# Routing, one-hot products and dispatch of a mixture-of-experts layer in two halves of four row tiles, and the residual sum as an accumulating transfer

**Profile.** One profiled execution on the slowest core, in us unless ns is written; L12 is line 12 of the kernel. 1 busy time (PEld: TensorE's weight loads), 2 busy tenths in 40 slices (PEclk: granted clock), 3 DMA queues, 4 the chain that ended last, 5 costly groups with the idle time before them and its releaser, 6 DMA issues.

```text
span 724.5 us, 11467 instructions
## 1 busy us (share of the span) xinstructions
PE 667.6 (92%) x4111; PEld 518.1 (72%) x4111; DVE 443.6 (61%) x1039; ACT 290.1 (40%) x685; POOL 110.4 (15%) x114
## 2 busy tenths in 40 slices
PE   6978999999999998799769768899999999999997
PEld 2726767576775856679657657788888888888885
DVE  0057755655646465556777555786766667777763
ACT  0242422213132153442643314555555555555550
POOL 0021010120201100000204244111112121111110
PEclk9999999999999999999899869999999999999999
DMA  8969934426154200101400565988887888888834
GB/s 301 431 218 380 302 143 171 160 86 246 30 216 140 107 0 1 58 1 31 204 1 1 194 259 140 324 307 295 295 285 268 280 280 296 295 293 287 276 77 174
DMA packets 33048, 142.29 MB, mean 196 GB/s; under 512 B 9732, under 2 KB 11652, under 8 KB 26236
## 3 DMA queue, kind: packets, MB, share of 16 engines
q1 hardware_dynamic: 28860, 132.97, 50.5%
q0 software_dynamic: 4160, 8.94, 5.3%
HBM read 123.16 MB, written 18.95 MB: 196 GB/s over the span
## 4 chain that ended last, share of the span: by engine, by line
PE 50%; DVE 7%; ACT 2%; issue 2%; POOL 1%; DVEq 0%; POOLq 0%
PE bank L771 20%; PE bank L790 5%; PE bank L780 4%; PE bank L792 4%; PE bank L791 4%; PE bank L417 2%; PE bank L831 2%; PE bank L728 1%; PE bank L591 1%; PE bank L592 1%; PE bank L593 1%; DVE qbuf L1160 1%; ACT attnHi L1002 1%; DVE attnLo L1441 1%; DVE stats L1150 1%
## 5 line engine op out<-in xcount | busy, mean ns | idle before, releaser
L771 PE MATMUL bank<-scratch,stream 128*128 128x160 f32 x1024 | 145.0, 303 | 3.9 <-DVE scratch L1546 2.3
L771 PEld LDWEIGHTS bank<-scratch,stream 128*128 128x128 f32 x1024 | 142.6, 192 | 6.6 <-DVE scratch L1546 2.6
L1576 DVE TENSOR_TENSOR w2lo<-stream,w2hi 128x512 fp32r<-128x512 f32 x128 | 87.7, 685 | 38.6 <-ACT w2hi L1024 38.5
L1024 ACT ACTIVATE w2hi<-stream 128x512 fp32r<-128x512 f32 x128 | 77.1, 614 | 0.0
L790 PE MATMUL bank<-w2hi,h1hi 128*128 128x512 f32 x128 | 52.1, 407 | 0.4 <-ACT scratch L1030 0.4
L1133 POOL DMA_INDIRECT acc<-late,tokens x15 | 20.4, 1360 | 202.5 <-DVE late L1564 202.5
L1578 DVE TENSOR_TENSOR h1lo<-scratch,h1hi 128x128 fp32r<-128x128 f32 x128 | 37.4, 292 | 21.0 <-ACT h1hi L1032 21.0
L792 PE MATMUL bank<-w2hi,h1lo 128*128 128x512 f32 x128 | 50.1, 391 | 0.0
L791 PE MATMUL bank<-w2lo,h1hi 128*128 128x512 f32 x128 | 49.7, 388 | 0.0
L1067 POOL TENSOR_TENSOR rstd<-ve,mhalf 128x1 f32<-128x1 f32 x24 | 13.2, 549 | 220.5 <-DVE ve L1156 220.5
L1030 ACT ACTIVATE scratch<-bank 128x160 f32<-128x160 f32 x128 | 36.9, 288 | 24.5 <-PE bank L771 24.5
(11 more groups left out here) (237 smaller groups left out, 1245.4 us busy)
## 6 DMA issues: line engine op xcount, KB each, us to landing
stream<-w SPq DMA_DIRECT2D x32, 2048.0 KB, 8.3
stream<-ctx_tr SPq DMA_DIRECT2D x8, 2048.0 KB, 7.8
stream<-ctx_nat SPq DMA_DIRECT2D x8, 2048.0 KB, 7.8
dispatched<-stageB SPq DMA_DIRECT2D x1, 5120.0 KB, 29.6
late<-dispatched SPq DMA_DIRECT2D x15, 256.0 KB
stream<-wqkv SPq DMA_DIRECT2D x1, 3072.0 KB, 24.1
stage<-phi SPq DMA_DIRECT2D x8, 256.0 KB, 7.6
acc<-x_all SPq DMA_DIRECT2D x1, 2048.0 KB, 14.9
```

The source lines that it names most:

```text
L771: last = nc.tensor.matmul(bank[2 + f % 2][:, 0:CAP], W1[q][:, k, f * P:(f + 1) * P], bufT[q][:, k, :], start=(k == 0), stop=(k == DK - 1))
L1024: nc.scalar.activation(w2hi[:, f, :], W2[q][:, f, :], ACT.Copy).then_inc(s["m_w2hi"], 1)
L1576: v.tensor_tensor(w2lo[:, f, :], W2[q][:, f, :], w2hi[:, f, :].bitcast(F32), ALU.subtract).then_inc(s["m_w2lo"], 1)
```

**Timings so far.**

| What | Value |
| --- | --- |
| Time, median of 3 runs | 727.22 us (725.91 to 727.45) |
| Profiled execution, its own time | 726.74 us |
| Profiled execution, its span | 724.5 us |
| TensorE (PE) busy | 667.6 us (92%) |
| VectorE (DVE) busy | 443.6 us (61%) |
| ScalarE (ACT) busy | 290.1 us (40%) |
| GpSimd (POOL) busy | 110.4 us (15%) |
| Mean granted TensorE clock | 0.964 of full |

**Task.**

```python
hidden_after_attn = hidden_states + proj_out            # output projection
ln2 = _layernorm(hidden_after_attn, ln2_weight, ln2_bias).reshape(-1, H_)
probs = jax.nn.softmax(ln2 @ router_weight.T, axis=-1)
top_p, top_i = jax.lax.top_k(probs, 2)                  # 16 experts, 2 for each row
onehot = jax.nn.one_hot(top_i.reshape(-1), E, dtype=jnp.int32)
pos = (jnp.cumsum(onehot, axis=0) * onehot).sum(-1) - 1  # place in the expert's buffer
keep = pos < cap                                        # cap = 160
buf = buf.at[exp_idx, pos_c].add(ln2[tok] * keep)
h2 = einsum(gelu(einsum(buf, moe_w1)), moe_w2)          # 16 experts, 512 -> 1024 -> 512
moe_out = zeros.at[tok].add(h2[exp_idx, pos_c] * gate * keep)
return hidden_after_attn + moe_out                      # and x = x + all of this
```

**Modification.**

- The routing tables are made for tiles 0 to 3 and for tiles 4 to 7. VectorE does `shifted(0)` after tile 5 of the projection stage, `chosen_experts(0)` after tile 6, and `positions(0)` after tile 7; then the same three for the second half.
- TensorE runs the count of the first half ahead of the last transposes, and the one-hot products of tiles 0 to 2, the second count and the product of tile 3 behind the last logits. The products of tiles 4 to 7 follow. Each half has PSUM banks of its own for logits and counts (4 and 5, 6 and 7).
- GpSimd no longer adds into `x_all`. The old `x_all` is written to `acc` once the second block is done, and one GpSimd transfer with `accum_op=ALU.add` adds `z3_all` to it. Loads of dispatched rows and ScalarE's copies into `rows_out` wait for that transfer (`acc_sum`).
- The scatters of the first half follow the first half's table, and those of the second half the second.

```diff
+            sp.wait_ge(s["b_x2"], NT)
+            sp.dma_start(acc[0:ROWS, :].rearrange("(r p) d -> p r d", p=P), x_all[:, :, :]).then_inc(s["acc_in"], 16)
...
-            sp.wait_ge(s["e_acc"], NT)
-            sp.dma_start(acc[0:ROWS, :].rearrange("(r p) d -> p r d", p=P), x_all[:, :, :]).then_inc(s["acc_in"], 16)
+            sp.wait_ge(s["acc_sum"], 16)
             sp.wait_ge(s["scattered"], 16 * NT * TOPK)
...
-            for step in range(NT + 2):
+            def cumulate(h):
+
+                pe.wait_ge(s["r_tables"], 3 * h + 2)
+                lo, hi = HT * h, HT * h + HT
+                nc.tensor.matmul(bank[5 + 2 * h][:, lo * E:hi * E], tri16[:, :], both[:, lo * E:hi * E], start=True, stop=False)
+                for r in range(hi - 1):
+                    at = max(r + 1, lo)
+                    last = nc.tensor.matmul(bank[5 + 2 * h][:, at * E:hi * E], ones16[:, :],
+                                            both[:, r * E:(r + 1) * E].unsqueeze(1).broadcast_to([P, hi - at, E]),
+                                            start=False, stop=(r == hi - 2))
+                last.then_inc(s["r_cum"], 1)
+
+            def router(r):
+                wait(pe, "e_te", r + 1)
+                for k in range(DK):
+                    last = nc.tensor.matmul(bank[4 + 2 * (r // HT)][:, r * E:(r + 1) * E], z5T[r % 2][:, k * P:(k + 1) * P], WrT[:, k, :],
+                                            start=(k == 0), stop=(k == DK - 1))
+                last.then_inc(s["e_l"], 1)
+
+            def hot(r):
+                pe.wait_ge(s["r_hot"], r + 1)
+                for k in range(DK):
+                    last = nc.tensor.matmul(bank[k][:, 0:CAP], z5[:, r, k * P:(k + 1) * P], onehot0[:, r, :],
+                                            start=(r == 0), stop=(r == NT - 1))
+                return last
+
+            for step in range(NT + 1):
                 if step < NT:
                     r = step
                     wait(pe, "e_h", r - 1)
@@ -728,29 +756,17 @@
                             last = nc.tensor.matmul(bank[r % 2][:, :], rows[:, j, r * P:(r + 1) * P], weights[:, j, :],
                                                     start=(part == 0 and j == 0), stop=(part == 2 and j == REP - 1))
                     last.then_inc(s["e_p"], 1)
+                if step == NT:
+                    cumulate(0)
                 if 1 <= step <= NT:
                     r = step - 1
                     wait(pe, "ln_e_z", r + 1)
                     wait(pe, "e_te", r - 1)
                     transposes(bank[2 + r % 2], z5[:, r, :]).then_inc(s["e_t"], 1)
                 if step >= 2:
-                    r = step - 2
-                    wait(pe, "e_te", r + 1)
-                    for k in range(DK):
-                        last = nc.tensor.matmul(bank[4][:, r * E:(r + 1) * E], z5T[r % 2][:, k * P:(k + 1) * P], WrT[:, k, :],
-                                                start=(k == 0), stop=(k == DK - 1))
-                    last.then_inc(s["e_l"], 1)
-
-            pe.wait_ge(s["r_tables"], 2)
-            nc.tensor.matmul(bank[5][:, 0:NT * E], tri16[:, :], both[:, :], start=True, stop=False)
-            for r in range(NT - 1):
-                later = NT - 1 - r
-                last = nc.tensor.matmul(bank[5][:, (r + 1) * E:NT * E], ones16[:, :],
-                                        both[:, r * E:(r + 1) * E].unsqueeze(1).broadcast_to([P, later, E]),
-                                        start=False, stop=(r == NT - 2))
-            last.then_inc(s["r_cum"], 1)
-
-
+                    router(step - 2)
+            router(NT - 1)
+            hot(0), hot(1), hot(2), cumulate(1), hot(3)
 
...
-            for r in range(NT):
-                pe.wait_ge(s["r_hot"], r + 1)
-                for k in range(DK):
-                    last = nc.tensor.matmul(bank[k][:, 0:CAP], z5[:, r, k * P:(k + 1) * P], onehot0[:, r, :],
-                                            start=(r == 0), stop=(r == NT - 1))
+            for r in range(HT, NT):
+                last = hot(r)
             last.then_inc(s["m_bufT"], 1)
...
-            act.wait_ge(s["r_tables"], 1)
-            nc.scalar.activation(pexp, lsh, ACT.Exp).then_inc(s["d_exp"], 1)
+                if r == HT + 1 or r == NT - 1:
+                    h = r // (NT - 1)
+                    c = slice(HT * E * h, HT * E * (h + 1))
+                    act.wait_ge(s["r_tables"], 3 * h + 1)
...
+                wait(act, "acc_sum", 16)
...
             for r in range(NT):
                 rsqrt("e", r)
 
-                pool.wait_ge(s["e_h"], r + 1)
-                nc.gpsimd.tensor_tensor(x_all[:, r, :], x_all[:, r, :], z3_all[:, r, :], ALU.add).then_inc(s["e_acc"], 1)
-
-
-            pool.wait_ge(s["r_tables"], 3)
+            pool.wait_ge(s["acc_in"], 16)
+            pool.dma_start(acc[0:ROWS, :].rearrange("(r p) d -> p r d", p=P), z3_all, accum_op=ALU.add).then_inc(s["acc_sum"], 16)
+
+
             pool.wait_ge(s["zeroed"], 64)
-            for r in range(NT):
-                for k in range(TOPK):
-                    c = k * NT + r
-                    pool.indirect_dma_start(
-                        out=dispatched, out_offset=bass.IndirectOffsetOnAxis(ap=scat[:, c:c + 1], axis=0),
-                        in_=z5w[:, r, :], in_offset=None, bounds_check=SLOTS - 1, oob_is_err=False,
-                    ).then_inc(s["scattered"], 16)
+            for h in range(2):
+                pool.wait_ge(s["r_tables"], 3 * h + 3)
+                for r in range(HT * h, HT * h + HT):
+                    for k in range(TOPK):
+                        c = k * NT + r
+                        pool.indirect_dma_start(
+                            out=dispatched, out_offset=bass.IndirectOffsetOnAxis(ap=scat[:, c:c + 1], axis=0),
+                            in_=z5w[:, r, :], in_offset=None, bounds_check=SLOTS - 1, oob_is_err=False,
+                        ).then_inc(s["scattered"], 16)
 
             pool.wait_ge(s["m_gate"], 1)
-            pool.wait_ge(s["acc_in"], 16)
+            pool.wait_ge(s["acc_sum"], 16)
...
+            def shifted(h):
+
+                dve.wait_ge(s["e_l"], HT * h + HT)
+                c, at = slice(HT * E * h, HT * E * (h + 1)), slice(HT * h, HT * h + HT)
+                link(v.tensor_reduce(lmax[:, at], by(bank[4 + 2 * h][:, c], E), AX_X, ALU.max))
+                v.tensor_tensor(by(lsh[:, c], E), by(bank[4 + 2 * h][:, c], E), lmax[:, at].unsqueeze(2).broadcast_to([P, HT, E]), ALU.subtract
+                                ).then_inc(s["r_tables"], 1)
+
+            def chosen_experts(h):
+
+                dve.wait_ge(s["d_exp"], CH + 1 + h)
+                c, at = slice(HT * E * h, HT * E * (h + 1)), slice(HT * h, HT * h + HT)
+                link(v.tensor_reduce(lsum[:, at], by(pexp[:, c], E), AX_X, ALU.add))
+                link(v.reciprocal(lrec[:, at], lsum[:, at]))
+                link(v.tensor_tensor(by(pr[:, c], E), by(pexp[:, c], E), lrec[:, at].unsqueeze(2).broadcast_to([P, HT, E]), ALU.mult))
+                for r in range(HT * h, HT * h + HT):
+                    ins = v.max(top8[:, 8 * r:8 * r + 8], pr[:, E * r:E * r + E])
+                link(ins)
+                for r in range(HT * h, HT * h + HT):
+                    ins = v.max_index(idx8[:, 8 * r:8 * r + 8], top8[:, 8 * r:8 * r + 8], pr[:, E * r:E * r + E])
+                link(ins)
+                link(v.tensor_copy(by_k(idxf, at), first2(idx8[:, :], at)))
+                link(v.tensor_tensor(by_ke(onehot, at), by_k(idxf, at).unsqueeze(3).broadcast_to([P, TOPK, HT, E]),
+                                     iota[:, 0:E].unsqueeze(1).unsqueeze(1).broadcast_to([P, TOPK, HT, E]), ALU.is_equal))
+                v.tensor_tensor(both[:, c], onehot[:, c], onehot[:, NT * E + HT * E * h:NT * E + HT * E * (h + 1)], ALU.add
+                                ).then_inc(s["r_tables"], 1)
+                v.tensor_copy(by_k(topp, at), first2(top8, at))
+                v.tensor_copy(z5w[:, at, D + 1:D + 3].rearrange("p r k -> p k r"), first2(top8, at))
+                v.tensor_copy(z5w[:, at, D + 3:DW].rearrange("p r k -> p k r"), first2(idx8[:, :], at)[:, 0:1, :])
+
+            def positions(h):
+
+                dve.wait_ge(s["r_cum"], h + 1)
+                at = slice(HT * h, HT * h + HT)
+                count = bank[5 + 2 * h][:, HT * E * h:HT * E * (h + 1)].rearrange("p (r e) -> p r e", e=E)
+                link(v.tensor_tensor(by_ke(picked, at), by_ke(onehot, at), count.unsqueeze(1).broadcast_to([P, TOPK, HT, E]), ALU.mult))
+                link(v.tensor_reduce(by_k(pos, at), by_ke(picked, at), AX_X, ALU.add))
+                v.tensor_scalar(by_k(keep, at), by_k(pos, at), float(CAP), None, ALU.is_lt)
+                link(v.scalar_tensor_tensor(out=by_k(slot, at), in0=by_k(idxf, at), scalar=float(CAP), in1=by_k(pos, at),
+                                            op0=ALU.mult, op1=ALU.add))
```

(40 more changed lines are left out.)

**After the run.** Faster: a run takes 1.4% less time than it did.

| What | Before | After |
| --- | --- | --- |
| Time, median | 726.57 us (722.49 to 727.45, 4 runs) | 713.56 us (712.30 to 720.88, 4 runs) |
| Ratio to before | | 0.9857, 95% interval 0.9808 to 0.9906 |
| Profiled execution, its own time | 726.74 us | 714.75 us |
| Profiled execution, its span | 724.5 us | 712.7 us |
| PE / DVE / ACT / POOL busy | 667.6 / 443.6 / 290.1 / 110.4 us | 662.5 / 438.4 / 290.3 / 101.8 us |

The change made the kernel 1.4% faster. It took 713.56 us, where 720.2 us were predicted. Taken from the first median of the kernel before, 727.22 us, the interval of the ratio gives 713 to 720 us.

A forecast was written before the change was run, and what follows sets the result against it. TensorE was taken to bound the kernel nearly everywhere except the routing. There 0.9 + 6.3 + 1.9 + 4.5 = 13.6 us replaces 20.9 us, a gain of 7.3 us; forecast 720.2 us, range 716.5 to 725.5 us.

The forecast's parts named there:

- The wait for the tables and the products: From last logits to last one-hot product: second half's tables 6.3 us, count held back 1.9 us, products left 4.5 us.
- The low clock in part of the products: Routing: TensorE works 0.71 of 9.0 us at clock 0.50, then eight tiles' products take 11.94 us at mean clock 0.75.
- The last logits: End of projection stage: about 3 us of first-half tables ahead of tile 7's normalisation, last logits some 0.9 us later.
- The accumulating transfer: Ahead of the scatters: over 40 us, expert 1's rows and gates over 8 us late, 730 us; slower, chance 0.10.
- What follows the stage: Behind the one-hot products: nothing but experts bound by TensorE follows, so the 7.3 us gain stays.

**Why the direction was right and the size too small.**

The main cause of the measured outcome is the place of the one-hot products. The stage from the first projection product to the last one-hot product shrank from 62.4 us to 52.9 us in one profile of the changed kernel and to 52.4 us in another, and what follows it took 288.1 to 288.3 us in every kernel profiled. Of these 9.5 us the replaced additions bring 3.3 us, and the halves behind them 6.2 us: the products' place some 5.3 us and the early tables by themselves some 0.9 us. (With the halves first, they bring 4.1 us and the replaced additions 5.4 us.)

- **The wait for the tables and the products, predicted to shrink from 20.9 to 12.7 us: right in its sum, less so in its parts.** It is 13.0 us: 8.4 us until the second half's products, which then take 4.6 us (4.5 predicted). With the products of all tiles moved behind both halves' tables that stretch took 19.6 us, and the stage 59.1 us, as long as with eight-tile tables; 0.9 us of it is a stricter wait in that kernel, for four one-hot matrices in place of one. Less these 0.9 us its tables took 7.0 us, not the 6.3 us predicted, and in the changed kernel the products ahead of the count hold it back by the remaining 1.4 us, not by 1.9 us (estimates from the two chains). Early tables alone gain little: they cost the projection stage 1.4 us (39.5 us against 38.1 us to the last logits) and save 2.0 us behind it (9.0 less 7.0 us), with 0.3 us less for the products. They pay because they let TensorE work while the second half is routed.
- **The low clock in part of the products: right.** In the kernel before TensorE works 0.7 of 9.0 us under the tables, and the eight products then take 11.9 us. With the products behind both tables and nothing under them they took 11.7 us. With unused copies of products under the tables, up to 0.5 us before the real ones, they took 9.0 us, at a granted clock of 1.00; with copies that left TensorE idle for the last 2.7 us, 10.65 us. The low clock is thus up to 2.7 us of the products. The copies hold the second count back, so that from the last logits to the last product they gained 1.3 us (18.3 us against 19.6 us). In the changed kernel the place of the products is worth 5.7 us of this stretch (19.6 less 0.9 less 13.0 us): these 1.3 us, and 4.4 us for the first half's products, which no longer stand behind the tables (9.0 us against 4.6 us). The changed kernel leaves TensorE idle for 1.8 us there (418.1 to 419.9 us), and its granted clock stayed at 1.00.
- **The last logits, predicted 0.9 us later relative to the stage's start: wrong, and this is the step that failed.** They come 1.6 us earlier (39.9 us against 41.5 us). The prediction added the 3 us of tables ahead of tile 7's normalisation, set some of GpSimd's freed time against them, and took the projection stage as bounded by TensorE, because it was busy 9.86 of 10 us in one window. But the normalisation (one instruction of VectorE for each of eight tiles) took 1.50 us beside GpSimd's addition into the residual, 0.55 us without it, and 1.50 us again with the additions put back. This was in part on the chain: over the whole stretch to the last logits TensorE was idle for 5.3 of 41.5 us, and with the additions replaced by the transfer, and whole tables, for 2.6 of 38.1 us, so that the last logits came 3.4 us sooner. The first half's tables then take 1.3 to 1.8 us back. The term is mis-sized by 2.5 us. The window of 10 us was not representative: the first two tiles and the last, where TensorE waits for a normalisation, lie outside it.
- **The accumulating transfer, feared at over 40 us as the way to a slower kernel: harmless, but not cheap.** It landed after 20.4 us; the plain write of the same 2 MB took 14.9 us in the kernel before, beside the weight loads, and 7.2 us where it is now, in idle time before the stage. The scatters behind the transfer took 13.1 us to land, and 3.2 us in a kernel with the same halves and no such transfer. Rows of expert 1 were asked for at 437.2 us, and TensorE took them up at 443 us without a wait.
- **What follows the stage, predicted unchanged: right**, within 0.2 us in all eight profiles.
- **The sum.** 727.22 us less the predicted gain of 7.3 us is 719.9 us; the forecast of 720.2 us has 0.3 us more, for which no term stands.
- **The rest of the miss, 4 of 6.6 us, lies ahead of the stage and is not shown to come from the change.** The stage's 9.5 us take the first median before, 727.22 us, to 717.7 us; 713.56 us was measured, and 716.54 us beside 727.12 us in a second comparison. The prediction took what lies ahead of the stage as fixed. It is not: the projection started anywhere between 369.1 and 378.5 us, later where the mean granted clock ahead of it was lower (0.98 at 369.1 us, 0.95 at 378.3 and 378.5 us), and with the full change at 371.6 and at 374.3 us. The kernel before took 721.9 to 731.2 us in 42 executions, the changed one 712.3 to 720.9 us in 8. Lowest against lowest that is 9.6 us, which is the stage's gain. So a median of three or four executions can be off by these 4 us, and both comparisons' intervals (0.9808 to 0.9906, and 0.9764 to 0.9898) hold 0.987, which is 9.5 us. Why the clock falls more often ahead of the stage in one execution than in another stays open, and as both comparisons came out below 0.987, a small gain there is not excluded.

The Trainium skill, "SBUF — State Buffer", section "Who interferes with whom", says that VectorE and GpSimd share a pair of SBUF ports, and that `tensor_scalar` on VectorE can block against GpSimd. The runs agree as far as they go: GpSimd's addition starts 0.07 us ahead of the normalisation and takes 1.29 us; taken away, the normalisation falls from 1.50 to 0.55 us. A wait until the addition's end would have made it 1.77 us (1.22 and 0.55 us), so the measured delay is shorter than the addition. That the ports are the cause is the page's account; the runs show only that the addition is.

**What to carry to other kernels.**

Splitting a serial chain of small table instructions gains little by itself, as most do not get shorter with half the data (9.0 us for eight tiles, some 7.0 us for four); it pays when the heavy engine's work for the first half can run under the second half's chain, and twice where idleness also costs that engine its clock. Before calling a stage bounded by one engine, look at its first and last tiles too, and at what a second engine's idle-looking work does to the durations of the first: here 1.3 us of GpSimd made 1 us of VectorE. Compare kernels by their stages where the part ahead of them moves by several microseconds from execution to execution. And when an experiment moves work behind a wait, check that the wait itself is the same one: here a stricter wait made 0.9 us of what looked like the price of the move.

**What the runs showed of the hardware.**

- One halving of the granted clock arrived a microsecond after work had been taken up again: TensorE idle from 424.4 to 427.1 us, the clock at 1.00 until 428 us, then at 0.50 until 431 us (the kernel with unused copies of four tiles' products under the tables, and one of them behind the second count).
- In the changed kernel an idle stretch of 1.8 us, between the second count and the second half's products, left the clock at 1.00, and one of 2.3 us in expert 1 (443.6 to 445.9 us) was followed by 0.50 as soon as work resumed. The stretch of 2.7 us above was followed by 0.50 too; filled with unused matmuls but for 0.5 us, the clock stayed at 1.00.
- An accumulating transfer of 2 MB held up the scatters (128 rows each) issued behind it on the same queue to a median of 13.1 us (8.7 to 17.6 us), against 3.2 us without it, though GpSimd spent only 1.8 us on it.
- VectorE's 128x512 f32 `tensor_scalar` took 1.50 us beside a 128x512 f32 addition of GpSimd's, and 0.55 us without it.
